# An expert-routed attention layer: last sequence in its own bank, last two sequences overlapped, first tiles' table on GpSimd

## The chip, the cores and the metric

The kernel runs on one core of a Trainium2 chip. The metric is the device time of one launch in microseconds; a lower number is better. TensorE does the matmuls, VectorE and ScalarE the elementwise work, GpSimd (POOL) small sums and indexed DMAs, SyncE (SP) the other DMAs.

## What is computed

The layer takes 16 sequences of 128 tokens with 128 channels. Each attends, with 16 heads of 8 channels, to 77 context rows; the result is added to the tokens. Then each token goes to one of 8 experts, the one with the largest router logit:

```python
x = x + tanh(g_xattn) * attention(ctx, ctx, layernorm(x), wq, wk, wv, wo)
t = layernorm(x).reshape(-1, 128)
route_prob = softmax(t @ switch_w + switch_b)
routes, scale = argmax(route_prob), max(route_prob)
y = gelu(t @ w1[routes] + b1[routes]) @ w2[routes] + b2[routes]
out = x + tanh(g_ffn) * scale * y
```

## The kernel before, in words

Each engine has a program of its own, written out by hand, with semaphores between them. The core has three stages: preparation (to some 38 us), the attention of the 16 sequences one after the other (to some 140 us), and the experts' products on 23 tiles of 128 tokens each.

**Attention.** The turns of the attention loop (line 950 on TensorE, 1324 on VectorE, 684 on ScalarE, 570 on GpSimd) are a pipeline. In turn b TensorE makes the scores of sequence b (`scores` L860, `shift_scores` L871), the value product of b-1 (`weigh_values`, L938), transpose and output product of b-2 (L883, L887) and the transposed norm and router of b-3 (L891, L924). VectorE normalises the value product (`normalise`: reciprocal L1184, attn L1186), adds the residual (L1199), takes statistics (L1205 to L1210), an inverse root by two Newton steps (L1219, L1222), the norm (L1228), and adds the router's bias (L1233). ScalarE has the exponentials and copies. All value products go to one PSUM bank, M1 (`ps1`); transpose, output product, norm and router share M0 (`ps0`). So the value product of a sequence can begin only when VectorE has normalised the one before. Three turns after the last scores (b = 16 to 18) empty the pipeline; between their steps TensorE has matmuls without a reader (`keep_clock`, L947).

**Routing.** The sequences are in groups, (0,4), (4,8), (8,10), (10,12) and (12,16). When a group's logits are there, VectorE finds the expert of each token (`group_experts`, L1254 to L1261), GpSimd sums the counts (`so_far`, L532), TensorE makes the ranks (`ranks`, L901 to L914), and VectorE the softmax scale and each token's slot (`group_scales` and `group_slots`, L1266 to L1286). GpSimd then scatters the group's rows, a sequence at a time, into a table in memory that has a part for each expert (L537).

**Tables of the tiles.** A tile is 128 rows of one expert. From the counts after 12 sequences, 5 tiles are known to be full: `early_tiles` (VectorE, L1310 to L1317, through `next_tiles` L1290 to L1305) works out the expert and the first row of each. It stands in VectorE's turn 15, behind the logits of sequence 12 and ahead of turn 16. SyncE waits for it (`early_row0`), loads the first-layer weights of tiles 0 and 1 (L430), waits for the scatters of the 12 sequences, and loads the rows (L437) of the 5 tiles and the other three weights in turn. The other 18 tiles come from a second table, made when the last group has its slots (L1365 to L1379); their weights are copied within SBUF by VectorE (L1400).

**Tiles.** For a tile TensorE transposes its rows (L1021), makes the up product (8 passes, L1034) and the down product (8 passes, L1047); ScalarE has the Gelu (L720) and, for the first five tiles, the copy of the transposed rows (L709); for the others VectorE copies them (L1407). VectorE adds bias and residual (L1415, L1424) and GpSimd scatters the result into the output (L578). TensorE's order per turn t is: transpose of t, up of t-1, down of t-2. Before the tiles ScalarE loads the table for Gelu (L711).

## Time and profile before

| | us |
|---|---|
| median of 3 runs | 202.89 |
| lowest and highest run | 201.1 and 206.8 |
| the profiled execution's own time | 201.25 |
| its span, first to last instruction | 199.5 |

The profile is of one execution. Its times count from the span's start. A row of the timeline has the start, the time from the first of its instructions to the end of the last, the engine, the line of the kernel, the operation, what it writes and reads, and in brackets how long its engine sat idle before it and what ended that.

### The profile page before, as it was taken

Reading aid. Unit: us, or ns where it says so; the run is one execution under the profiler, and the core shown is the slowest. Engines: PE = TensorE matmul, PEld = TensorE weight load, DVE = VectorE, ACT = ScalarE, POOL = GpSimd, SP = SyncE. Lnnn points to the kernel's source line nnn. Section 1 sums busy time; section 2 is a strip of 40 time slices with the busy share of each in tenths; the row PEclk is TensorE's granted clock in tenths of the full one; section 3 lists DMA queues with packets and bytes.
Section 4 is the critical chain, followed back from the end, with each engine's and each line's share of the span. In section 5 each row is a group of like instructions: output and inputs, shape, how many; then the busy total and the mean of one; then the engine's idle time right before and its main releaser. Section 6 shows DMA issues by size and latency. Waiting matters only on the chain.

```text
span 199.5 us, 4889 instructions
## 1 busy us (share of the span) xinstructions
PE 175.3 (88%) x1530; PEld 146.9 (74%) x1531; DVE 135.2 (68%) x531; ACT 87.5 (44%) x256; POOL 73.2 (37%) x122
## 2 busy tenths in 40 slices
PE   7779985999999999999999992878898899999930
PEld 3549754888888888788879882743597899999920
DVE  4879937466876886688888878253855766767430
ACT  0446564455454455445355440001465456556420
POOL 7343004732221168322563403000343354554550
PEclk9999999999999999999999996555599999999985
DMA  4779939000000002000020101661023533331000
GB/s 125 210 212 296 254 88 340 11 0 3 0 0 3 2 3 75 31 3 0 30 79 5 53 0 56 166 199 32 28 81 96 142 85 107 98 82 57 28 11 0
DMA packets 13236, 15.44 MB, mean 77 GB/s; under 512 B 2109, under 2 KB 9616, under 8 KB 13212
## 3 DMA queue, kind: packets, MB, share of 16 engines
q1 hardware_dynamic: 11708, 11.96, 21.6%
q0 software_dynamic: 1504, 3.17, 4.5%
q8 instruction: 13, 0.21, 0.5%
q14 instruction: 11, 0.09, 0.1%
HBM read 10.90 MB, written 4.68 MB: 78 GB/s over the span
## 4 chain that ended last, share of the span: by engine, by line
PE 81%; DVE 6%; ACT 4%; issue 3%; POOL 1%; DVEq 1%; ACTq 0%; POOLq 0%
PE ps L938 17%; PE ps_t L1047 10%; PE ps_t L860 10%; PE ps_e L1034 5%; PE ps_t L1034 5%; PE ps_t L871 4%; PE ps_e L844 4%; PE ps L887 4%; PE ps_t L754 2%; PE ps L883 2%; PE ps L924 2%; PE ps L891 2%; PE ps L739 2%; PE ps L793 2%; PE ps_t L770 2%
## 5 line engine op out<-in xcount | busy, mean ns | idle before, releaser
L938 PE MATMUL ps<-v_bd,probs 128*128 128x90 f32 (+2 forms) x320 | 43.2, 283 | 0.4 <-DVE rows L1199 0.4
L387 POOL TENSOR_TENSOR k_bd<-k_t,halfmask 128x512 f32<-128x512 f32 (+1 forms) x32 | 21.9, 708 | 54.8 <-PE ps_t L871 49.0
L938 PEld LDWEIGHTS ps<-v_bd,probs 128*128 128x128 f32 (+1 forms) x320 | 41.1, 203 | 0.8 <-DVE rows L1199 0.7
L675 ACT ACTIVATE probs<-ps_t 128x512 f32<-128x512 f32 (+1 forms) x48 | 23.2, 530 | 21.1 <-PE ps_t L871 21.1
L578 POOL DMA_INDIRECT out_rows<-res,tok x23 | 22.3, 970 | 24.7 <-DVE res L1424 19.8
L537 POOL DMA_INDIRECT row_table<-rows,slot_int x16 | 16.0, 1000 | 33.9 <-DVE slot_int L1286 30.8
L1047 PE MATMUL ps_t<-w_sb,hid 128*128 x184 | 24.7, 277 | 1.3 <-DVE yb L1415 0.9
L1047 PEld LDWEIGHTS ps_t<-w_sb,hid 128*128 128x128 f32 x184 | 22.4, 192 | 1.8 <-issue 1.8
L860 PE MATMUL ps_t<-q_t,k_bd 64*128 64x128 f32 (+1 forms) x320 | 22.1, 280 | 1.4 <-ACT probs L675 1.4
L860 PEld LDWEIGHTS ps_t<-q_t,k_bd 64*128 64x128 f32 (+1 forms) x320 | 18.8, 183 | 2.6 <-ACT probs L675 1.6
L1175 DVE TENSOR_REDUCE shift<-ps_e 128x12 bf16<-128x924 f32 x16 | 17.8, 1110 | 2.6 <-PE ps_e L844 2.6
L720 ACT ACTIVATE hid<-ps_e,b_sb 128x128 f32<-128x128 f32 x48 | 13.7, 368 | 10.2 <-PE ps_e L1034 7.2
L663 ACT ACTIVATE attn_t<-ps 128x128 f32<-128x128 f32 x16 | 4.4, 277 | 28.7 <-PE ps L883 28.7
L720 ACT ACTIVATE hid<-ps_t,b_sb 128x128 f32<-128x128 f32 x44 | 12.6, 370 | 8.1 <-PE ps_t L1034 8.1
L1415 DVE TENSOR_TENSOR yb<-ps_t,b_bc 128x128 f32<-128x128 f32 x23 | 6.7, 292 | 12.9 <-issue 7.0
L1034 PE MATMUL ps_e<-xg_t,w_tile 128*128 128x128 f32 x96 | 13.7, 289 | 0.4 <-ACT xg_t L709 0.4
L1034 PE MATMUL ps_t<-xg_t,w_tile 128*128 128x128 f32 x88 | 12.4, 285 | 0.9 <-DVE xg_t L1407 0.7
L1034 PEld LDWEIGHTS ps_e<-xg_t,w_tile 128*128 128x128 f32 x96 | 12.5, 203 | 0.8 <-ACT xg_t L709 0.7
L1034 PEld LDWEIGHTS ps_t<-xg_t,w_tile 128*128 128x128 f32 x88 | 11.1, 198 | 1.7 <-DVE xg_t L1407 1.1
L378 ACT ACTIVATE k_bdb<-k_bd 128x512 bf16<-128x512 f32 (+1 forms) x28 | 11.2, 450 | 0.3 <-POOL k_bd L387 0.2
L1199 DVE TENSOR_TENSOR rows<-ps,x_sb 128x128 f32<-128x128 f32 x16 | 4.7, 291 | 7.8 <-PE ps L887 7.7
L1400 DVE COPY w_tile<-w_sb 128x512 f32 x18 | 7.7, 427 | 2.9 <-issue 1.1
(195 smaller groups left out, 299.3 us busy)
## 6 DMA issues: line engine op xcount, KB each, us to landing
ctx_t<-row_table SPq DMA_DIRECT2D x23, 129.0 KB
w_sb<-in_L_ffn_w SPq DMA_DIRECT2D x1, 2048.0 KB, 8.6
w_tile<-in_L_ffn_w SPq DMA_DIRECT2D x5, 256.0 KB, 2.7
row_table<-guard SPq DMA_DIRECT2D x1, 1032.0 KB, 10.1
x_sb<-in_x SPq DMA_DIRECT2D x4, 256.0 KB, 6.0
rows<-in_ctx SPq DMA_DIRECT2D x4, 154.0 KB
b_bc<-in_L_ffn_b SPq DMA_DIRECT2D x1, 512.0 KB, 5.5
out_rows<-res,tok POOLq DMA_INDIRECT x23
```

What stands on the lines that cost most here:

```text
L378: last = act.activation(k_bdb[:, k % 2, :].rearrange("p (h l) -> p h l", h=HH)[:, :, keys], k_bd[:, k % 2, part].rearrange("p (h l) -> p h ...
L387: last = nc.gpsimd.tensor_tensor(k_bd[:, k % 2, part].rearrange("p (h l) -> p h l", h=HH), src[:, :, keys], mask[:, :, keys], ALU.mult)
L537: pool.indirect_dma_start(out=table, out_offset=bass.IndirectOffsetOnAxis(ap=slot_int[:, b:b + 1], axis=0), in_=rows[:, b, :], in_offset=None,
L578: pool.indirect_dma_start(out=out, out_offset=bass.IndirectOffsetOnAxis(ap=tok[:, t:t + 1].bitcast(U32), axis=0), in_=res[t % RING][:, :], ...
L675: act.activation(probs[0:rows_used, b % 2, c0 * P:c1 * P], bank[3 + n][0:rows_used, 0:(c1 - c0) * P], ACT.Exp, scale=SCALE).then_inc(exp_d ...
L720: last = act.activation(hid[:, t % 2, c, :], bank[2 + t % 2][:, c * P:c * P + P], ACT.Gelu_apprx_tanh, bias=b1_sb[:, bass.ds(e, 1), c])
L844: last = pe.matmul(place, q_tb[half, b, :], k_bdb[half, k % 2, h0 * L:h1 * L], start=(h0 == 0 or r == 1), stop=True, skip_group_check=True)
L860: ins = pe.matmul(chunk_place(c), k_bd[half, k % 2, cols], q_t[half, b, :], start=c in (0, 4, 8), stop=False, skip_group_check=True)
L938: last = pe.matmul(place, probs[0:m, b % 2, c * P:c * P + P], values.broadcast_to([m, times, h1 - h0, HV]), start=(c == 0), stop=(c == CH ...
L1034: last = pe.matmul(bank[2 + t % 2][:, c * P:c * P + P], w1_tile[:, t % W1_RING, c * P:c * P + P], xg_t[:, t % 2, :], start=(c == 0), stop= ...
L1047: last = pe.matmul(bank[4 + t % 2][:, 0:D], hid[:, t % 2, c, :], w2_sb[:, bass.ds(e, 1), c, :].rearrange("p a d -> p (a d)"), start=(c == ...
L1175: dve.tensor_reduce(maxima[:, :, 0:PER_BANK], ps_e[:, 0:2, 0:PER_BANK * L].rearrange("p r (h l) -> p r h l", l=L), AX, ALU.max)
```

## The change

- Sequence 15 has its value product in bank 4 and its transpose and output product in bank 5 (score banks that its exponentials have freed); the norm and router of 13 go to bank 3 and those of 15 to bank 5. The buffers of attention result, statistics and norm are doubled. The attention loops stop after turn 15, and the rest of 13, 14 and 15 is written out.
- The last group is split in (12,14) and (14,16).
- The first tiles' table is made by GpSimd: VectorE only shifts the counts. GpSimd makes running sums, scatters the first half of group (10,12), and then the experts, first rows and what the late tiles start from (`first`, with the new semaphore `rest_ready`).
- SyncE waits for the whole table and the 12 sequences' scatters, then loads rows and weights of each early tile in turn.
- The last ranks stand ahead of all tiles, without waits for weights or table. A tile's transpose stands behind the up product of the one before. ScalarE copies the rows of tiles 0 and 1 before the Gelu table is loaded.

```diff
-    GROUPS = [(0, 4), (4, 8), (8, 10), (10, 12), (12, 16)]
+    GROUPS = [(0, 4), (4, 8), (8, 10), (10, 12), (12, 14), (14, 16)]
...
+        V_PLACE = {B - 1: bank[4]}
+        O_PLACE = {B - 1: bank[5]}
+        N_PLACE = {B - 3: bank[3], B - 1: bank[5]}
...
             sp.wait_ge(early_row0, 1)
-            for t in range(2):
-                load_w1(t)
+            sp.wait_ge(early_expert, 1)
             sp.wait_ge(early_bucketed, 16 * EARLY_SEQS)
             for t in range(EARLY):
-                if t >= 2:
-                    load_w1(t)
                 load_rows(t)
+                load_w1(t)
...
+            pool.wait_ge(early_ended, 1)
+            step(pool.tensor_copy(early_n[:, :], early_full[:, :]))
+            step(pool.tensor_tensor(early_gap[:, 0:E - 1], so_far[:, 0, 1:E], early_n[:, 0:E - 1], ALU.subtract))
+            step(pool.tensor_tensor(early_run[:, 0, E // 2:], early_n[:, :], so_far[:, 0, :], ALU.subtract))
+            for n, by in enumerate((1, 2, 4)):
+                step(pool.tensor_tensor(early_run[:, (n + 1) % 2, E // 2:], early_run[:, n % 2, E // 2:],
+                                        early_run[:, n % 2, E // 2 - by:E // 2 + E - by], ALU.add))
+            scatter_half(group_ending(EARLY_SEQS - 1), 0)
...
+            step(pool.tensor_scalar(past, past, 0.0, 1.0, ALU.max, ALU.min))
...
+            pool.tensor_scalar(row0_int[:, 0:EARLY], early_own[:, :], float(P), None, ALU.mult).then_inc(early_row0, 1)
+            pool.tensor_copy(expert[:, 0:EARLY], early_sums[:, :, 0]).then_inc(early_expert, 1)
...
+            pool.tensor_tensor(first[:, :], so_far[:, 0, :], used[:, :], ALU.add).then_inc(rest_ready, 1)
+            count_group(N_G - 2)
+            scatter_half(N_G - 2, 0)
             scatter_half(N_G - 1, 0)
...
+            copy_attn(B - 2)
+            copy_norms(B - 3)
+            guess_inverse_std(B - 2)
+            copy_attn(B - 1)
+            route_exp(N_G - 2)
+            guess_inverse_std(B - 1)
+            copy_norms(B - 2)
+            copy_norms(B - 1)
+            route_exp(N_G - 1)
+            for t in range(2):
+                rows_copy(t)
             act.activation(gelu_warm[:, :], zero_col[:, :], ACT.Gelu_apprx_tanh)
...
+            pe.wait_ge(exp_done, T_BANKS * B)
+            weigh_values(B - 1, 0)
+            attn_transpose(B - 2, B - 2)
+            weigh_values(B - 1, 1)
+            project_out(B - 2)
+            weigh_values(B - 1, 2)
+            norm_transpose(B - 3, B - 3)
+            attn_transpose(B - 1, B - 1)
+            router(B - 3)
+            project_out(B - 1)
+            pe.wait_ge(x1_done, B - 1)
+            keep_clock(2)
+            norm_transpose(B - 2, B - 2)
+            keep_clock(1)
+            router(B - 2)
+            pe.wait_ge(x1_done, B)
+            norm_transpose(B - 1, B - 1)
+            keep_clock(1)
+            router(B - 1)
+            keep_clock(2)
+            ranks(N_G - 1)
+            for t in range(2):
                 rows_transpose(t)
-                if t >= 2:
-                    up(t - 1)
-                    down(t - 2)
+                up(t)
+            rows_transpose(2)
+            pe.wait_ge(ld_w2, 16)
+            pe.wait_ge(early_expert, 1)
+            down(0)
+            for t in range(2, TILES):
+                up(t)
+                if t + 1 < TILES:
+                    rows_transpose(t + 1)
+                down(t - 1)
             down(TILES - 1)
...
+            normalise(B - 2)
+            newton_step(B - 3, 0)
+            newton_step(B - 3, 1)
+            norm(B - 3, B - 3)
+            residual(B - 2, B - 2)
+            norm_stats(B - 2)
+            normalise(B - 1)
+            router_bias(B - 3)
+            group_experts(N_G - 2)
+            residual(B - 1, B - 1)
+            norm_stats(B - 1)
+            newton_step(B - 2, 0)
+            newton_step(B - 2, 1)
+            norm(B - 2, B - 2)
+            newton_step(B - 1, 0)
+            newton_step(B - 1, 1)
+            norm(B - 1, B - 1)
+            router_bias(B - 2)
+            group_slots(N_G - 2)
+            router_bias(B - 1)
+            group_experts(N_G - 1)
             group_slots(N_G - 1)
```

TensorE, the end of the attention, before: behind the value product of sequence 14 (bank `ps1`). L883 is the transpose of 14, L938 the value product of 15, L887 the output product of 14.

```order
L938 MATMUL ps1<-v_bd,probs 128x72 [waits exp_done]
L938 MATMUL ps1<-v_bd,probs 128x72
L883 MATMUL ps0<-ident,attn 128x128 [waits lg_done,attn_done]
L938 MATMUL ps1<-v_bd,probs 128x4x18 [waits exp_done]
L938 MATMUL ps1<-v_bd,probs 128x4x18
L938 MATMUL ps1<-v_bd,probs 128x5x18 x2
L887 MATMUL ps0<-wo_g,attn_t 128x128 [waits at_done]
L938 MATMUL ps1<-v_bd,probs 128x5x18 [waits exp_done,x1_done]
L938 MATMUL ps1<-v_bd,probs 128x5x18 x2
```

The same place after; L943 and L947 are the transposes and output products, L999 the value product.

```order
L999 MATMUL ps1<-v_bd,probs 128x72 [waits exp_done]
L999 MATMUL ps1<-v_bd,probs 128x72
L999 MATMUL ps_t<-v_bd,probs 128x4x18 [waits exp_done]
L999 MATMUL ps_t<-v_bd,probs 128x4x18
L999 MATMUL ps_t<-v_bd,probs 128x5x18 x2
L943 MATMUL ps0<-ident,attn 128x128 [waits lg_done,attn_done]
L999 MATMUL ps_t<-v_bd,probs 128x5x18 [waits exp_done]
L999 MATMUL ps_t<-v_bd,probs 128x5x18 x2
L999 MATMUL ps_t<-v_bd,probs 128x90
L947 MATMUL ps0<-wo_g,attn_t 128x128 [waits at_done]
L999 MATMUL ps_t<-v_bd,probs 128x72 [waits exp_done]
```

The transpose of 14 has moved behind the first part of 15's value product, which goes to another bank (`ps_t`) and so no longer waits behind it.

VectorE, between the slots of group (10,12) and the normalisation of 14, before: the end of the first tiles' table, then the reciprocal.

```order
L1305 SCALAR_TENSOR_TENSOR own_tile<-skipped,first,tile_no 128x5 [waits route_step]
L1313 TENSOR_SCALAR row_int<-own_tile 128x5 [waits route_step]
L1315 TENSOR_SCALAR taken<-tiles_end 128x8
L1316 TENSOR_TENSOR used<-taken 128x8 [waits route_step]
L1317 TENSOR_TENSOR first<-first,used 128x8 [waits route_step]
L1184 RECIPROCAL rden<-ps 128x16 [waits pv_mm,route_step]
L1186 TENSOR_TENSOR attn<-ps,rden 128x128 [waits rden_done]
```

The same place after: slots (L1354 to L1357), logits (L1302), reciprocal (L1253).

```order
L1352 TENSOR_SCALAR early_full<-early_end 128x8 [waits route_step]
L1354 TENSOR_TENSOR slot_m<-ps,onehotb 128x16
L1356 TENSOR_REDUCE slot<-slot_m 128x2 [waits route_step]
L1357 CAST slot_int<-slot 128x2 [waits route_step]
L1302 TENSOR_TENSOR logits<-ps,sbias 128x8 [waits lg_mm]
L1253 RECIPROCAL rden<-ps 128x16 [waits pv_mm]
L1255 TENSOR_TENSOR attn<-ps,rden 128x128 [waits rden_done]
```

The table's 16 instructions are gone from here but for the shift (L1352), which stands ahead of the slots.

ScalarE, from the last router exponential (L681) to the first Gelu, before:

```order
L681 ACTIVATE lexp<-lsub 128x32 [waits lsub_done]
L711 ACT_TABLE_LOAD
L711 ACTIVATE gelu_warm<-zero_col 128x1
L709 ACTIVATE xg_t<-ps_e 128x128 [waits xgt_mm,early_expert,ld_b1]
L709 ACTIVATE xg_t<-ps_e 128x128 [waits xgt_mm]
L717 TENSOR_LOAD expert
L717 ISA x2
```

And after (L732 is the exponential, L755 the row copies):

```order
L732 ACTIVATE lexp<-lsub 128x16 [waits lsub_done]
L755 ACTIVATE xg_t<-ps_e 128x128 [waits xgt_mm] x2
L772 ACT_TABLE_LOAD
L772 ACTIVATE gelu_warm<-zero_col 128x1
L777 TENSOR_LOAD expert [waits early_expert,ld_b1]
L777 ISA x2
```

Both row copies have moved ahead of the load of the Gelu table.

## Rows read from the trace of the kernel before

**Rows 1.** Windows: stretch, its length, busy us (instructions), granted clock, DMA share, GB/s.

```profile
120.15:123.85 3.70, 0.00 (x0) 0.00 (x0) 3.23 (x17) 0.00 (x0) 1.96 (x2) 0.70 0.20 71
...
121.60:145.50 23.90, 18.30 (x71) 12.43 (x73) 13.31 (x63) 4.34 (x14) 3.15 (x4) 0.50 0.35 100
...
156.00:190.00 34.00, 33.92 (x301) 33.52 (x299) 22.45 (x87) 19.80 (x70) 17.36 (x18) 1.00 0.29 82
```

**Rows 2.** Timeline, 118 to 124: start, duration, instruction, count, idle before and its releaser.

```profile
118.61 1.54 PE L938 MATMUL ps<-v_bd,probs 128*128 128x90 f32 x12
...
119.62 0.16 DVE L1233 TENSOR_TENSOR logits<-ps,sbias 128x8 f32<-128x8 f32 x1
...
123.22 0.26 DVE L1184 RECIPROCAL rden<-ps 128x16 f32<-128x16 f32 x1
...
123.85 0.47 PE L883 MATMUL ps<-ident,attn 128*128 128x128 f32 x1 [3.71 <-DVE attn L1186]
```

**Rows 3.** Timeline, VectorE's steps between 124 and 142.

```profile
124.71 0.35 DVE L1228 TENSOR_SCALAR rows<-rows,mv,rstd 128x128 f32<-128x128 f32 x1
...
126.50 0.29 DVE L1199 TENSOR_TENSOR rows<-ps,x_sb 128x128 f32<-128x128 f32 x1 [1.44 <-PE ps L887]
...
127.48 0.15 DVE L1210 TENSOR_SCALAR half_var<-mv 128x1 f32<-128x1 f32 x1
...
131.04 0.26 DVE L1184 RECIPROCAL rden<-ps 128x16 f32<-128x16 f32 x1 [0.79 <-PE ps L938]
...
139.45 0.19 DVE L1254 TENSOR_REDUCE lmax<-logits 128x4 f32<-128x32 f32 x1
...
140.34 0.19 DVE L1261 TENSOR_TENSOR onehotb<-is_max,pick 128x32 bf16<-128x32 f32 x1
...
141.74 0.17 DVE L1286 CAST slot_int<-slot 128x4 uint32<-128x4 f32 x1
```

**Rows 4.** GpSimd: a group by form, then timeline of its neighbours.

```profile
L532 POOL TENSOR_TENSOR so_far<-so_far,onehotb 128x8 bf16<-128x8 bf16 x12 | 2.4, 198 | 3.2 <-DVE onehotb L1261 2.6
...
107.05 0.47 POOL L532 TENSOR_TENSOR so_far<-so_far,onehotb 128x8 bf16<-128x8 bf16 x2
...
107.59 0.16 DVE L1210 TENSOR_SCALAR half_var<-mv 128x1 f32<-128x1 f32 x1 [0.20 <-DVE mv L1208]
...
121.81 0.97 POOL L537 DMA_INDIRECT row_table<-rows,slot_int  x1 [0.30 <-issue]
```

**Rows 5.** Timeline, SyncE's loads; last the page's issue row (KB, us to landing).

```profile
125.93 1.62 SPq L437 DMA_DIRECT2D ctx_t<-row_table  x2
...
131.60 0.34 SPq L437 DMA_DIRECT2D ctx_t<-row_table  x1
...
w_tile<-in_L_ffn_w SPq DMA_DIRECT2D x5, 256.0 KB, 2.7
```

**Rows 6.** Timeline, the first tiles, 140 to 156.

```profile
140.14 1.28 ACT L711 ACT_TABLE_LOAD   x1
...
144.27 0.28 ACT L709 ACTIVATE xg_t<-ps_e 128x128 f32<-128x128 f32 x1 [2.38 <-PE ps_e L1021]
...
146.43 1.15 PE L1047 MATMUL ps_t<-w_sb,hid 128*128 x8 [0.24 <-ACT hid L720]
...
148.69 0.29 DVE L1415 TENSOR_TENSOR yb<-ps_t,b_bc 128x128 f32<-128x128 f32 x1 [1.74 <-PE ps_t L1047]
...
155.02 0.28 DVE L1407 COPY xg_t<-ps_e 128x128 f32<-128x128 f32 x1
```

**Rows 7.** Timeline, two turns of the tile loop.

```profile
158.90 0.28 DVE L1407 COPY xg_t<-ps_e 128x128 f32<-128x128 f32 x1
...
159.18 0.27 PE L1021 MATMUL ps_e<-ident,ctx_t 128*128 128x128 f32 x1
...
160.75 0.28 DVE L1407 COPY xg_t<-ps_e 128x128 f32<-128x128 f32 x1
```

More of the change, by code:

```diff
@@ L57, in flamingo_layer @@
     LATE = TILES - EARLY
-    assert EARLY_SEQS == GROUPS[-1][0] and 0 < EARLY <= W1_RING
+    assert EARLY_SEQS in [g[1] for g in GROUPS] and 0 < EARLY <= W1_RING
     assert LATE >= -(-(NTOK - EARLY * P) // P) + E - 1
@@ L567, in keys_ahead, with step @@
                 scatter_half(group_ending(b - 5), 1)
-                scatter_half(n, 0)
-            for b in range(B + 3):
+                if b - 4 != EARLY_SEQS - 1:
+                    scatter_half(n, 0)
+            for b in range(B):
                 keys_ahead(b)
+            done = [0]
+            def step(ins):
+                ins.then_inc(early_step, 1)
+                done[0] += 1
+                pool.wait_ge(early_step, done[0])
+            pool.wait_ge(early_ended, 1)
+            step(pool.tensor_copy(early_n[:, :], early_full[:, :]))
@@ new lines, in _ @@
+            ends = early_run[:, 1, E // 2:]
+            past = early_terms[:, :, 0, :]
+            step(pool.tensor_tensor(past, tile_no[:, 1:EARLY + 1].rearrange("p (t a) -> p t a", a=1).broadcast_to([P, EARLY, E]),
+                                    ends.rearrange("p (a e) -> p a e", a=1).broadcast_to([P, EARLY, E]), ALU.subtract))
+            step(pool.tensor_scalar(past, past, 0.0, 1.0, ALU.max, ALU.min))
+            step(pool.tensor_tensor(early_terms[:, :, 1, :], past,
+                                    early_gap[:, :].rearrange("p (a e) -> p a e", a=1).broadcast_to([P, EARLY, E]), ALU.mult))
@@ new lines, in _ @@
+            for half in (4, 2):
+                step(pool.tensor_tensor(early_terms[:, :, :, 0:half], early_terms[:, :, :, 0:half],
+                                        early_terms[:, :, :, half:2 * half], ALU.add))
+            step(pool.tensor_tensor(early_sums[:, :, :], early_terms[:, :, :, 0], early_terms[:, :, :, 1], ALU.add))
+            step(pool.tensor_tensor(early_own[:, :], early_sums[:, :, 1], tile_no[:, 0:EARLY], ALU.add))
+            pool.tensor_scalar(row0_int[:, 0:EARLY], early_own[:, :], float(P), None, ALU.mult).then_inc(early_row0, 1)
@@ L700, in attention @@
                     round_keys(act, b + 2, b + 2)
-            for b in range(B + 3):
-                attention(b)
-            route_exp(N_G - 1)
             def rows_copy(t):
@@ L709, in rows_copy @@
                 act.activation(xg_t[:, t % 2, :], bank[t % 2][:, 0:P], ACT.Copy).then_inc(early_xgt_done, 1)
+            for b in range(B):
+                attention(b)
+            copy_attn(B - 2)
[9 more added lines that the diff above has]
+                rows_copy(t)
             act.activation(gelu_warm[:, :], zero_col[:, :], ACT.Gelu_apprx_tanh)
             act.wait_ge(ld_b1, 16)
-            act.wait_ge(early_expert, 1)
             def gelu(t):
@@ L879, in attn_transpose @@
                 pe.wait_ge(attn_done, b + 1)
-                if k >= 2:
+                if k >= 2 and b not in O_PLACE:
                     pe.wait_ge(lg_done, b - 1)
-                pe.transpose(M0[:, 0:P], attn[:, :], ident[:, :]).then_inc(at_mm, 1)
+                pe.transpose(O_PLACE.get(b, M0)[:, 0:P], attn[:, b % 2, :], ident[:, :]).then_inc(at_mm, 1)
             def project_out(b):
                 pe.wait_ge(at_done, b + 1)
-                pe.matmul(M0[:, 0:D], attn_t[:, :], wo_g[:, :], start=True, stop=True).then_inc(wo_mm, 1)
+                pe.matmul(O_PLACE.get(b, M0)[:, 0:D], attn_t[:, b % 2, :], wo_g[:, :], start=True, stop=True).then_inc(wo_mm, 1)
             def norm_transpose(b, k):
                 pe.wait_ge(xn2_done, b + 1)
-                pe.transpose(M0[:, 0:P], rows[:, b, D:2 * D], ident[:, :]).then_inc(x2t_mm, 1)
+                pe.transpose(N_PLACE.get(b, M0)[:, 0:P], rows[:, b, D:2 * D], ident[:, :]).then_inc(x2t_mm, 1)
             def ranks(n):
@@ L923, in router @@
                     ranks(n)
-                pe.matmul(M0[:, 0:E], xn2_t[:, :], sw_sb[:, :], start=True, stop=True).then_inc(lg_mm, 1)
+                pe.matmul(N_PLACE.get(b, M0)[:, 0:E], xn2_t[:, b % 2, :], sw_sb[:, :], start=True, stop=True).then_inc(lg_mm, 1)
             def weigh_values(b, n):
@@ L946, in keep_clock @@
                 for _ in range(n):
-                    pe.matmul(bank[3][:, :], busy_src[:, 0:P], busy_src[:, :], start=True, stop=True)
+                    pe.matmul(bank[2][:, :], busy_src[:, 0:P], busy_src[:, :], start=True, stop=True)
             def attention(b):
@@ L1008, in _ @@
             energies(0, 0)
-            for b in range(B + 3):
+            for b in range(B):
                 attention(b)
-            ranks(N_G - 1)
-            pe.wait_ge(ld_w2, 16)
-            pe.wait_ge(early_expert, 1)
             def rows_transpose(t):
@@ L1357, in _ @@
             row_max(0, 0)
-            for b in range(B + 3):
+            for b in range(B):
                 attention(b)
+            normalise(B - 2)
[19 more added lines that the diff above has]
+            group_experts(N_G - 1)
             group_slots(N_G - 1)
```

136 lines of the change are left out of this document (60 added, 76 removed).

## The prediction

> **What bounds the kernel now.** I read the windows first: busy time and granted clock of each engine, stretch by stretch. From 156 to 190 us TensorE is busy 33.92 of 34.00 us at clock 1.00: that stretch is full and the change leaves its work alone [rows 1]. Between 121.6 and 145.5 the clock is 0.50, the lower of the two levels (1.2 GHz), and just ahead of that TensorE has done nothing for 3.70 us [rows 1]. So I read that hole in the timeline. The value product of sequence 14 ends at 118.61 + 1.54 = 120.15. VectorE has the router logits of sequence 12 at 119.62, but starts the reciprocal of sequence 14 only at 123.22; the transpose behind it starts at 123.85 and names VectorE's attn as what it waited for, 3.71 us [rows 2]. Between 119.78 and 123.22 VectorE works the 16 instructions of the first tiles' table. Sequence 15 goes through the same accumulator bank, so its value product stands behind sequence 14's normalisation, and its own reciprocal starts at 131.04 [rows 3]. Then follows a chain of single steps, the last slots at 141.74 + 0.17 = 141.91 [rows 3], and behind them the tiles, whose first down product starts at 146.43 [rows 6]. Whatever comes out ahead of the tiles comes out of the total, as the tiles fill TensorE.
>
> The sum is made against the profiled execution: 201.25 us, of which the span is 199.5 and 1.75 lies outside. The median of the runs shown is 202.89, 1.64 above it.
>
> **The change part by part.** *Table to GpSimd, own bank for sequence 15.* VectorE keeps one instruction more (the shift, about 0.2) and loses the rest, so it can normalise sequence 14 at about 120.25 instead of 123.22: 3.0 us. TensorE need not idle: sequence 15's products follow at 120.15, and 12 passes cost 1.54 at the full clock [rows 2], so its three parts (20 passes) 2.6 with two small products between them. VectorE normalises 14 and norms 13 by 122.1 (123.22 to 124.71 + 0.35 is 1.84 [rows 2, 3]); the output product of 14 is there by about 122.8, its residual and statistics take 126.50 to 127.48 + 0.15, 1.13 [rows 3], and the reciprocal of 15 starts at 124.0. That is 7.0 us ahead of 131.04.
>
> *Two sequences side by side, last group split.* From 124.0 I queue VectorE's work: normalise 0.5; transpose (0.47 at the lower clock [rows 2]) and a short product, some 0.8, to the logits of 13 at 125.3 and 0.2 for them; experts of group (12,14) 139.45 to 140.34 + 0.19, 1.1 [rows 3]: 126.6; residual and statistics of 15, 1.13: 127.7; twice Newton and norm (1.84 less the normalisation's 0.5, 1.34): 130.4; logits of 14, 0.2; scales and slots of the group, 140.53 to 141.91 less the 0.2 that this spent waiting, 1.2: 131.8; logits of 15, 0.2; experts 1.1: 133.1; ranks, scales and slots 1.4: 134.5. Before it was 141.91, so 7.4. TensorE's transposes and products for 14 and 15 lie beside this queue; the splitting adds a second set of experts, scales and slots (about 2.3 in all), which is why the 7.0 hardly grows although the two sequences overlap. Matmuls that only keep the clock stand where TensorE waits anyhow.
>
> *Ports.* GpSimd's table runs beside VectorE's norms of 13 and 14. The trace has one such place: two small GpSimd sums start at 107.05 and take 0.47, and VectorE's last step of the statistics starts behind them, after 0.20 of idle time [rows 4]. Bounds for the four exposed steps: 0 and 4 x 0.20 = 0.8. I take 0.2, since most steps beside GpSimd show no such gap. The Trainium skill ("Advanced Engine Details and Errata", VectorE Performance Modes) says that VectorE's two-port modes and GpSimd's instructions block each other, which speaks against this change; by that rule the sum would hold the full 0.8, 0.6 more than mine, and no run here shows it fourfold. So far: 7.4 - 0.2 = 7.2, slots at 134.7, and the same for the start of the tiles, since the last rank products stand just ahead of both.
>
> *GpSimd's table and the loads behind it.* GpSimd starts when VectorE has the early counts, at about 119.4, just ahead of the logits at 119.62 [rows 2]. A sum of 8 columns takes 0.198 [rows 4], say 0.26 with its wait; 15 such up to the experts are 3.9, and the two scatters that stand between them 0.97 and 0.30 each [rows 4], 2.5: ready at 125.8. The scatters end some 2.3 earlier and land at about the same time (before, the second ended at 122.78 and SyncE's first row load stood at 125.93 [rows 4, 5]). SyncE now waits for all of it before any weight load, then alternates rows and weights; a pair of loads took 1.62, of which one is 0.34, so 1.28 per load, and a weight tile lands in 2.7 [rows 5]. First weights: 125.8 + 0.7 + 1.3 + 2.7 = 130.5, needed when the tiles begin, about 134.7; the fifth 8 x 1.28 later, 140.7, needed four turns later, above 142. Cost 0, hidden by VectorE's queue; the cover is gone once the table is later than 130.0. Behind the table on GpSimd stand the sums and scatters of group (12,14), wanted from 131.8 on, and VectorE waits for the rest of the table (what is left for the late tiles) behind its last slots: 0 both. Bounds for one table step: 0.2 by the sums, 1.0 by GpSimd's scatter [rows 4]; the steps have 5 to 80 columns, so I stay near the first.
>
> *First tiles.* ScalarE now copies the rows of tiles 0 and 1 before it loads the Gelu table. Before, the load (1.28) stood at 140.14, ahead of the tiles, and the second copy at 144.27 was the last thing before the Gelu [rows 6]. Now the load lies between that copy and the Gelu: 1.28 less the little that waited, 1.2 later for the first down product, if the clock is at the lower level there again; at the full clock the two up products end so much sooner that it costs 0. I take 1.2, as the hole ahead of the tiles is still there. Then VectorE's first tile sum came at 148.69, 2.26 after its product began, though that one took 1.15 [rows 6]; 1.1 are unexplained. Bounds: all of it comes back or none; I take 0.5 saved. From there to the copy for tile 5 at 155.02 [rows 6] it is VectorE's own queue, 6.33, the same instructions in the same order. Its rows come from two scatters after the last slots instead of four, so they are not late. The new place of a tile's transpose, behind the up product instead of ahead of it, changes no work: 0, with a bound in the rivals.
>
> Sum: -7.2 + 1.2 - 0.5 = -6.5, so 194.75 on the profiled execution's scale and 196.4 on the median's. The three runs lie from 0.15 below to 5.5 above the profiled one; I forecast 195.2.
>
> **The rivals.** *The clock stays up.* TensorE fell to the lower level in the 3.70 hole, and was back only after the tiles had begun [rows 1]. If the sequence 15 products and the filler keep it at 2.4 GHz, the table load costs nothing and the 1.1 come back: -7.4 - 1.1 = -8.5, 192.75. Against it: by my own queue TensorE still waits over 2 us for the norm of 14. The Trainium skill ("TensorE: Matmul & The Clock Gate", Part 1) has the slow clock as the default and steady work as what lifts it; the trace agrees with its fall at the hole, and by that rule this rival needs a fuller TensorE than I see.
>
> *The table comes late.* At 0.75 for a table step the 15 steps take 7.4 more: ready at 133.2, first weights at 137.9, 3.2 later than needed: 198.0. With the ports at their bound on top, 198.6. For it: none of these forms runs on GpSimd in the trace. Against it: 0.198 for the nearest one.
>
> *The tile loop gets slower than before.* The transpose of tile t+1 now stands behind the up product of t, and its copy on VectorE must be done 1.0 later instead of a whole turn later. Before, a transpose at 159.18 was copied at 160.75, a lag of 1.57 [rows 7]. A turn of TensorE is 17 matmul records, and 301 of them in 34.00 us make it 1.92 [rows 1]; an up product is about half of it. If that lag stays, up products come 0.9 + 1.57 + 0.33 = 2.80 apart, 0.88 x 18 tiles = 16 more: 211. From a lag of 1.05 on (0.36 x 18 = 6.5) the gain is eaten. Against it: VectorE's turn is 160.75 - 158.90 = 1.85, under TensorE's [rows 7], and what VectorE does ahead of the copy waits for a product that is then already done, so the lag should shrink to about 0.3.
>
> **How the numbers follow.** Forecast (193.5 to 197.5) 0.64; clock up 0.12; table late or VectorE's queue longer 0.19; tile loop slower 0.05. The range goes from 192.0 to 199.5: from the clock rival with a little margin, over the late table with half of the median's 1.64. About 2% is what a measurement of this kernel tells from no change, so under 198.8 counts as faster: 0.64 + 0.12 + half of 0.19 is 0.85; same 0.11 (the other half and a little of the last); slower 0.04.
>
> **What would show it.** Right: no hole on TensorE near 120 to 124; the reciprocal of 15 near 124; last slots near 134.5; first weights landed ahead of the first up product; the table load between the second row copy and the first Gelu; a tile's turn still 1.92. Wrong: the first up product waiting for a weight load (table late), turns above 2.0 with TensorE waiting for VectorE's row copy, or the slots later than 138.

## The result, and the profile after

The changed kernel takes 194.68 us (median of 10 runs, 193.03 to 199.61), the kernel before 201.88 (10 runs, 200.32 to 206.80). The ratio is 0.9626, 95% interval 0.9567 to 0.9685: 3.7% faster. The forecast was 195.2. Some executions of either kernel take a few per cent longer at a lower clock; the medians count them, the ratios here and below do not.

Its profiled execution took 197.62 (span 195.9). In it TensorE's clock dropped twice in stages that the change leaves alone, which put everything from there on 5.03 later: VectorE's reciprocal of sequence 13 starts at 119.47 where it was 114.44, the value product of 14 at 123.64 where it was 118.61 [rows 2]. So that stages can be compared, every time below that is called *on the scale of before* has such a shift taken off.

Timeline of the changed kernel, the place of [rows 2] and on to the last slots (start, duration, instruction, count, idle before and releaser):

```profile
123.64 1.54 PE L999 MATMUL ps<-v_bd,probs 128*128 128x90 f32 x12
...
125.02 1.07 PE L999 MATMUL ps_t<-v_bd,probs 128*128 128x72 f32 x8
...
125.22 0.26 DVE L1253 RECIPROCAL rden<-ps 128x16 f32<-128x16 f32 x1 [0.33 <-PE ps L999]
...
125.93 0.27 PE L943 MATMUL ps<-ident,attn 128*128 128x128 f32 x1
...
126.04 1.02 PE L999 MATMUL ps_t<-v_bd,probs 128*128 128x90 f32 x8
...
127.15 0.56 PE L999 MATMUL ps_t<-v_bd,probs 104*128 104x72 f32 x4
...
128.40 0.25 DVE L1253 RECIPROCAL rden<-ps_t 128x16 f32<-128x16 f32 x1
...
133.11 0.48 PE L951 MATMUL ps<-ident,rows 128*128 128x128 f32 x1 [2.47 <-DVE rows L1297]
...
136.81 1.09 POOL L547 DMA_INDIRECT row_table<-rows,slot_int  x1 [3.55 <-DVE slot_int L1357]
...
137.45 0.42 DVE L1339 TENSOR_SCALAR rows<-lsum,tanhs 128x2 f32<-128x2 f32 x1
...
138.32 0.17 DVE L1357 CAST slot_int<-slot 128x2 uint32<-128x2 f32 x1
```

The hole of 3.71 is gone: sequence 15's products (ps_t, the own bank) follow 14's at once, the transpose of 14's result (125.93) no longer stands idle, and VectorE normalises 14 at 125.22, which is 120.19 on the scale of before, where it was 123.22 [rows 2]. Sequence 15 follows at 123.37 instead of 131.04, the last slots end at 133.46 instead of 141.91 [rows 3]. TensorE's longest wait in this stretch now is 2.47, for the norm of 14.

Windows of the changed kernel; the first two are the stretches of [rows 1] moved by 5.03, the third is the time at the lower clock, the last a full stretch of the tile loop:

```profile
125.18:128.88 3.70, 2.65 (x25) 2.45 (x23) 2.95 (x13) 0.85 (x3) 2.37 (x5) 1.00 0.12 40
126.63:150.53 23.90, 18.30 (x107) 13.85 (x108) 16.94 (x82) 9.63 (x32) 10.87 (x22) 0.71 0.49 136
131.06:144.71 13.65, 10.09 (x44) 6.83 (x44) 10.48 (x52) 5.16 (x16) 5.76 (x13) 0.50 0.55 156
152.00:186.00 34.00, 33.97 (x301) 33.85 (x302) 23.21 (x89) 19.52 (x69) 17.62 (x18) 1.00 0.27 78
```

In the 3.70 where TensorE did nothing it is now busy 2.65 at clock 1.00. The lower level comes 4.4 later and lasts 13.65 instead of 23.9 [rows 1]; in a second profile, below, it comes 2.8 later and lasts 17.07. The tile loop is what it was: 301 records in 34.00.

GpSimd's table and the loads behind it; the last row is the page's issue row:

```profile
124.41 0.19 POOL L593 CAST early_n<-early_full 128x8 f32<-128x8 int32 x1 [4.34 <-DVE early_full L1352]
...
126.80 1.01 POOL L547 DMA_INDIRECT row_table<-rows,slot_int  x1 [0.80 <-POOL early_run L599]
...
131.74 0.19 POOL L616 CAST expert<-early_sums 128x5 int32<-128x5 f32 x1
...
132.98 0.36 SPq L447 DMA_DIRECT2D ctx_t<-row_table  x1
...
134.12 0.36 SPq L440 DMA_DIRECT2D w_tile<-in_L_ffn_w  x1
...
w_tile<-in_L_ffn_w SPq DMA_DIRECT2D x5, 256.0 KB, 2.9
```

The table is ready at 131.93, the first weights by their issue and the 2.9 at 137.0. The first tiles, and two turns of the loop:

```profile
137.87 0.28 ACT L755 ACTIVATE xg_t<-ps_e 128x128 f32<-128x128 f32 x1 [1.10 <-issue]
...
138.19 2.07 PE L1079 MATMUL ps_e<-xg_t,w_tile 128*128 128x128 f32 x8 [0.37 <-ACT xg_t L755]
...
140.81 1.28 ACT L772 ACT_TABLE_LOAD   x1
...
143.48 1.73 PE L1092 MATMUL ps_t<-w_sb,hid 128*128 x8 [0.35 <-ACT hid L780]
...
145.37 0.29 DVE L1492 TENSOR_TENSOR yb<-ps_t,b_bc 128x128 f32<-128x128 f32 x1 [1.87 <-PE ps_t L1092]
...
151.69 0.28 DVE L1484 COPY xg_t<-ps_e 128x128 f32<-128x128 f32 x1
...
156.86 0.27 PE L1066 MATMUL ps_e<-ident,ctx_t 128*128 128x128 f32 x1
...
157.41 0.28 DVE L1484 COPY xg_t<-ps_e 128x128 f32<-128x128 f32 x1
```

The first up product waits for the row copy, not for weights, and the Gelu table is loaded behind the second copy, as expected. The first down product waits 0.35 for the Gelu. A transpose's copy comes 0.55 behind it, not 1.57 [rows 7].

### The profile page after: what moved, and what is told of

Its sections match the earlier page's. It is cut to its first block, busy times and chain, and to the rows that moved or that the text cites. A ratio compares the mean times of both kernels' runs of the same rounds, so it can differ in the third digit from the quotient of the medians.

```text
span 195.9 us, 4898 instructions
## 1 busy us (share of the span) xinstructions
PE 174.1 (89%) x1523; PEld 147.8 (75%) x1524; DVE 134.2 (69%) x527; ACT 88.4 (45%) x257; POOL 78.1 (40%) x144
## 4 chain that ended last, share of the span: by engine, by line
PE 82%; DVE 6%; issue 4%; ACT 4%; POOL 1%; ACTq 0%; DVEq 0%; POOLq 0%
PE ps L999 18%; PE ps_t L920 11%; PE ps_t L1092 10%; PE ps_e L1079 6%; PE ps_t L1079 5%; PE ps_t L931 4%; PE ps_e L904 4%; PE ps L947 3%; PE ps_t L814 2%; PE ps_t L830 2%; PE ps L951 2%; PE ps L943 2%; PE ps L853 2%; PE ps_e L820 2%; PE ps L984 2%
## 5 line engine op out<-in xcount | busy, mean ns | idle before, releaser
L999 PE MATMUL ps<-v_bd,probs 128*128 128x90 f32 (+1 forms) x300 | 40.3, 283 | 0.0
L999 PEld LDWEIGHTS ps<-v_bd,probs 128*128 128x128 f32 x300 | 38.5, 203 | 0.2
L1092 PE MATMUL ps_t<-w_sb,hid 128*128 x184 | 25.3, 281 | 1.0 <-DVE yb L1492 0.5
L920 PE MATMUL ps_t<-q_t,k_bd 64*128 64x128 f32 (+1 forms) x320 | 23.6, 293 | 1.4 <-ACT probs L726 1.4
L1092 PEld LDWEIGHTS ps_t<-w_sb,hid 128*128 128x128 f32 x184 | 22.9, 196 | 2.0 <-issue 2.0
L920 PEld LDWEIGHTS ps_t<-q_t,k_bd 64*128 64x128 f32 (+1 forms) x320 | 20.0, 194 | 2.7 <-ACT probs L726 1.6
L547 POOL DMA_INDIRECT row_table<-rows,slot_int x16 | 16.2, 1012 | 12.8 <-DVE slot_int L1357 8.9
L1492 DVE TENSOR_TENSOR yb<-ps_t,b_bc 128x128 f32<-128x128 f32 x23 | 6.7, 292 | 11.6 <-issue 5.9
L1079 PE MATMUL ps_t<-xg_t,w_tile 128*128 128x128 f32 x88 | 13.0, 294 | 0.9 <-DVE xg_t L1484 0.5
L904 PE MATMUL ps_e<-k_bdb,q_tb 64*128 64x154 bf16 (+1 forms) x64 | 9.1, 317 | 0.3 <-PE ps_e L904 0.3
## 6 DMA issues: line engine op xcount, KB each, us to landing
row_table<-guard SPq DMA_DIRECT2D x1, 1032.0 KB, 10.5
```

Of the source, the lines that this page charges most:

```text
L547: pool.indirect_dma_start(out=table, out_offset=bass.IndirectOffsetOnAxis(ap=slot_int[:, b:b + 1], axis=0), in_=rows[:, b, :], in_offset=None,
L904: last = pe.matmul(place, q_tb[half, b, :], k_bdb[half, k % 2, h0 * L:h1 * L], start=(h0 == 0 or r == 1), stop=True, skip_group_check=True)
L920: ins = pe.matmul(chunk_place(c), k_bd[half, k % 2, cols], q_t[half, b, :], start=c in (0, 4, 8), stop=False, skip_group_check=True)
L999: last = pe.matmul(place, probs[0:m, b % 2, c * P:c * P + P], values.broadcast_to([m, times, h1 - h0, HV]), start=(c == 0), stop=(c == CH ...
L1079: last = pe.matmul(bank[2 + t % 2][:, c * P:c * P + P], w1_tile[:, t % W1_RING, c * P:c * P + P], xg_t[:, t % 2, :], start=(c == 0), stop= ...
L1092: last = pe.matmul(bank[4 + t % 2][:, 0:D], hid[:, t % 2, c, :], w2_sb[:, bass.ds(e, 1), c, :].rearrange("p a d -> p (a d)"), start=(c == ...
```

## The experiments

All twelve start from the changed kernel. The question was which of the prediction's terms carry the gain, and which zeros are zeros because something hides them. The table has each run's median and its ratio to the kernel before as timed beside it, with the 95% interval; then, from its profile and on the scale of before, VectorE's reciprocal of 15, the end of the last slots, the first up product, the first down product, tile 5's row copy and the end of the span.

| kernel | median | ratio | recip. 15 | slots | up | down | copy 5 | end |
|---|---|---|---|---|---|---|---|---|
| before | 201.88 | 1 | 131.04 | 141.91 | 141.94 | 146.43 | 155.02 | 199.50 |
| changed | 194.68 | 0.963 (0.957 to 0.969) | 123.37 | 133.46 | 133.16 | 138.45 | 146.66 | 190.87 |
| changed, again | 193.42 | 0.961 (0.956 to 0.966) | 123.37 | 133.46 | 133.17 | 139.04 | 147.60 | 191.78 |
| table on VectorE | 196.67 | 0.979 (0.973 to 0.985) | 126.75 | 136.97 | 136.77 | 142.05 | 150.90 | 195.62 |
| shared bank | 193.38 | 0.962 (0.956 to 0.968) | 124.25 | 134.32 | 134.02 | 139.31 | 146.95 | 191.16 |
| one last group | 194.38 | 0.964 (0.952 to 0.976) | 123.37 | 132.98 | 132.92 | 138.21 | 146.12 | 191.69 |
| transpose ahead | 192.72 | 0.960 (0.953 to 0.966) | 123.36 | 133.45 | 133.16 | 138.99 | 147.39 | 191.29 |
| Gelu load first | 192.73 | 0.958 (0.950 to 0.965) | 123.34 | 133.43 | 133.44 | 138.39 | 146.80 | 191.03 |
| table + 8 steps | 195.13 | 0.967 (0.957 to 0.978) | 123.35 | 133.52 | 133.88 | 139.83 | 148.69 | 193.23 |
| table + 24 steps | 200.02 | 0.992 (0.987 to 0.997) | 123.36 | 135.45 | 138.08 | 144.60 | 153.16 | 197.67 |
| weights first | 194.78 | 0.968 (0.960 to 0.976) | 123.38 | 133.46 | 133.66 | 138.94 | 146.58 | 191.17 |
| more filler | 194.09 | 0.960 (0.952 to 0.968) | 123.36 | 133.09 | 132.62 | 138.63 | 147.29 | 191.58 |
| filler, weights, Gelu | 192.50 | 0.955 (0.948 to 0.962) | 123.36 | 133.08 | 133.39 | 138.13 | 146.56 | 190.77 |
| filler, copied weights | 193.43 | 0.963 (0.956 to 0.970) | 123.34 | 133.42 | 133.44 | 138.37 | 146.76 | 191.34 |

**The changed kernel once more**, for a second profile.

> The changed kernel itself, once more, beside the kernel before on the same chip. Every account expects the same gain, 7 to 8 us (193 to 194), and, from VectorE's reciprocal of sequence 13 on, the same stretch as in the changed kernel's first profile: reciprocal of 15 8.9 later, the last slots 19.0 later, the first down product 24.0, tile 5's row copy 32.2, the last tile's sum 69.0, each within 0.4. If the granted clock rises at another place among the first tiles, the later of these move with it.

Up to the first up product the two profiles agree within 0.01. The later part is 0.9 longer in the second, and there the clock fell at 124.46 instead of 126.03 and rose at 141.53 instead of 139.68: differences under 1 us behind that point are no finding in what follows.

**The table back on VectorE.**

```diff
-            pool.wait_ge(early_ended, 1)
-            step(pool.tensor_copy(early_n[:, :], early_full[:, :]))
...
+                if b - 3 == EARLY_SEQS:
+                    early_tiles()
...
```

> The changed kernel, but the first tiles' table stands on VectorE again, between the router logits of sequence 12 and the normalisation of sequence 14, as before; GpSimd keeps only its scatters. Theory (VectorE's queue sets the start of the tiles): the 16 instructions from 119.78 to 123.22 of the kernel before, 3.4 us, go back into the one queue that the end hangs on, so the time is 3.0 to 3.6 above that of the changed kernel, about 196.7 where that has 193.4. Rival (the own bank carries the gain, the table is hidden beside sequence 15's value products): at most 0.8 more, 193.4 to 194.2. Rival (the clock carries it): TensorE's hole is back and the lower level lasts some 10 us longer, as in the kernel before; then most of the 7.5 us goes back, 199 or more.

```profile
124.39 0.17 DVE L1357 TENSOR_TENSOR first<-first,used 128x8 f32<-128x8 f32 x1
...
124.59 0.26 DVE L1224 RECIPROCAL rden<-ps 128x16 f32<-128x16 f32 x1
...
125.23 0.33 PE L914 MATMUL ps<-ident,attn 128*128 128x128 f32 x1 [2.81 <-DVE attn L1226]
```

The normalisation of 14 stands behind the table's last step again, 3.02 later than in the changed kernel, and the last slots 3.51 later. The time is 3.25 above the changed kernel's 193.42, 3.3 to 3.6 by the ratios. The first theory holds: of the gain, 3.0 to 3.6 is VectorE's queue freed of the table.

**Sequence 15 in the shared bank.**

```diff
-        V_PLACE = {B - 1: bank[4]}
+        V_PLACE = {}
...
-            weigh_values(B - 1, 0)
             attn_transpose(B - 2, B - 2)
+            weigh_values(B - 1, 0)
```

> The changed kernel, but sequence 15's value product goes through the bank that all others use, so it stands behind the normalisation of sequence 14. Theory, by the changed kernel's own trace: the product of 15 would start after the transpose of sequence 14's result, 1.2 us later than now, and end about 0.9 after the place where VectorE now comes to its reciprocal, so 0.9 to 1.2 above the changed kernel, about 194.4 where that has 193.4. Rival (the bank and the table gain separately, 3.0 the table and 4.0 the bank, as the prediction's step from 131.04 to 124.0 can be read): 4 us above, 197.4. Rival (VectorE is late for it anyway): nothing, 193.4.

The reciprocal of 15 and the slots are 0.88 and 0.86 later, as the first theory had it; the end moves by less than the two profiles of the changed kernel differ. The rival of 4 us is out. The bank is worth 0.9 up to the tiles. What remains of the 8.45 at the slots, 8.45 - 3.51 - 0.86 = 4.1, was not run by itself. It holds the new order, in which the last two sequences no longer wait for each other, and also what table and bank do only together. One part of it can be read: the value product of 15, which before stood behind the hole, at the lower clock.

```profile
124.12 1.85 PE L938 MATMUL ps<-v_bd,probs 128*128 128x72 f32 x8
...
126.85 2.02 PE L938 MATMUL ps<-v_bd,probs 128*128 128x90 f32 x8 [0.38 <-DVE rows L1199]
...
129.89 1.11 PE L938 MATMUL ps<-v_bd,probs 104*128 104x72 f32 x4
```

Before, its three parts take 4.98; in the changed kernel, at clock 1.00, the same three take 1.07 + 1.02 + 0.56 = 2.65 (first timeline). How much of these 2.3 reaches the slots was not tested.

**One last group.**

```diff
-    GROUPS = [(0, 4), (4, 8), (8, 10), (10, 12), (12, 14), (14, 16)]
+    GROUPS = [(0, 4), (4, 8), (8, 10), (10, 12), (12, 16)]
...
-            group_experts(N_G - 2)
...
-            group_slots(N_G - 2)
...
```

> The changed kernel with the last four sequences as one group again (12 to 16), so VectorE has one set of experts, scales and slots less and GpSimd's last four scatters all stand behind the last slots. Theory (the prediction's step: the second set is 2.3 on VectorE's queue): the last slots 2 earlier, the time 1.5 to 2 lower unless the four scatters then come too late for tile 5. Rival (by the changed kernel's trace VectorE did the first set while it would have waited for the products of 15 anyway): the last slots move by 0.4 at most, and the time stays within 0.6 of 193.4. Rival (the scatters decide): tile 5 waits for its rows, 1 or more above 193.4.

The last scale in this run:

```profile
131.51 0.23 DVE L1337 TENSOR_SCALAR rows<-lsum,tanhs 128x4 f32<-128x4 f32 x1
```

The slots end 0.48 earlier, not 2, and nothing of it is left at the end. Most of the second set of experts and slots stands where VectorE would have waited anyhow. Of the 0.48, 0.19 is the last scale: it takes 0.23 here and 0.42 in the changed kernel, where a scatter of GpSimd starts 0.64 ahead of it (136.81 in the first timeline).

**The next tile's transpose ahead of the up product, and the Gelu table load first.**

```diff
             for t in range(2, TILES):
-                up(t)
                 if t + 1 < TILES:
                     rows_transpose(t + 1)
+                up(t)
                 down(t - 1)
```

> The changed kernel, but from tile 3 on the transpose of the next tile's rows stands ahead of the up product of this one instead of behind it. Theory (the order changes no work, TensorE is full either way): within 0.6 of the changed kernel, 192.8 to 194.0, a tile's turn 1.9 in both. Rival (the lag of VectorE's row copy shows): TensorE waits for the copy in the changed kernel, 0.3 or more a turn over 18 turns, so this one is over 5 us faster, 188. Rival (the new order is what frees VectorE's queue): this one is slower by 0.2 a turn or more, 197.

```diff
+            act.activation(gelu_warm[:, :], zero_col[:, :], ACT.Gelu_apprx_tanh)
             for t in range(2):
                 rows_copy(t)
-            act.activation(gelu_warm[:, :], zero_col[:, :], ACT.Gelu_apprx_tanh)
```

> The changed kernel, but ScalarE loads the Gelu table before the two row copies, as before, not behind them. Theory (the prediction's term of 1.2): the first down product starts 1.2 earlier and the time is 1.2 lower, about 192.2 where the changed kernel has 193.4. Rival (the second up product ends at the same place anyway, and the load now holds up the first row copy): the first down product moves by 0.5 at most either way, 192.9 to 193.9.

Both are within 0.7 of the changed kernel's 193.42. With the Gelu load first, the first up product is 0.27 later and the first down product 0.06 and 0.65 earlier than in the two profiles of the changed kernel: nearer the rival's 0.5 at most than the term of 1.2. Between the slots and the first down product stand two up products of 2.07 each at the lower clock, with or without the load.

**GpSimd's table later, by 8 and by 24 steps.**

```diff
             pool.wait_ge(early_ended, 1)
+            for _ in range(24):
+                step(pool.tensor_copy(early_n[:, :], early_full[:, :]))
             step(pool.tensor_copy(early_n[:, :], early_full[:, :]))
```

> The changed kernel with 8 more copies of 8 columns at the start of GpSimd's table, each waiting for the one before (some 0.27 each by the table's own steps, 2.2 in all). Theory (cover as the changed kernel's trace has it: the first weights land at about 137.0 by their issue at 134.12 and the page's 2.9, the first up product starts at 138.19, so 1.2 is hidden): the first up product waits for its weights, 1.0 late, 194.4 where the changed kernel has 193.4. Rival (the prediction's cover, gone once the table is later than 130.0 on its scale): the table is ready at 126.9 there, 3.1 is hidden, nothing is lost: 193.4. Rival (GpSimd's steps hold VectorE up): the last slots move too, by 0.3 or more, with the weights landed in time.

> The same with 24 copies, 6.5 in all. Theory (1.2 hidden): the first up product is 5.3 late, 198.7. Rival (3.1 hidden): 3.4 late, 196.8. By either, TensorE waits for the weights, not for the row copies, and VectorE's last slots stay where they are. Rival (ports): 24 more GpSimd steps beside VectorE's norms, experts and slots make these longer by up to 0.2 each, the last slots 1 or more later.

With 8 steps, two up products that wait for their weights:

```profile
133.75 2.05 PE L1081 MATMUL ps_e<-xg_t,w_tile 128*128 128x128 f32 x8 [1.01 <-DMA w_tile<-in_L_ffn_w]
...
137.34 2.05 PE L1081 MATMUL ps_t<-xg_t,w_tile 128*128 128x128 f32 x8 [0.97 <-DMA w_tile<-in_L_ffn_w]
```

With 24, the last ranks wait for GpSimd's sums, which stand behind its table:

```profile
139.16 0.48 POOL L542 TENSOR_TENSOR so_far<-so_far,onehotb 128x8 bf16<-128x8 bf16 x2
...
139.78 0.17 PE L963 MATMUL ps<-onehotb,before 128*128 128x16 bf16 x1 [2.75 <-POOL so_far L542]
...
140.19 0.17 DVE L1356 TENSOR_TENSOR slot_m<-ps,onehotb 128x16 f32<-128x16 f32 x1 [2.24 <-PE ps L976]
```

The table came 2.01 and 6.08 later (by the end of its row numbers), the first up product 0.72 and 4.92: 1.2 to 1.3 was hidden there, as the first theory said. Further on little or none of that room is left: tile 5's copy is 1.1 to 2.0 and 5.6 to 6.5 later than in the two profiles of the changed kernel. No theory had the slots move by 2.0 with 24 steps for the reason that the rows show: the sums that the prediction names behind the table, wanted here before the last ranks. It is not the ports: of VectorE's 49 instructions from the reciprocal of 14 to the last scale, 48 take as long as in the changed kernel within 0.04, and the 49th is shorter.

**Weights of two tiles first; more filler; both, with the Gelu load first.**

```diff
+            for t in range(2):
+                load_w1(t)
             sp.wait_ge(early_bucketed, 16 * EARLY_SEQS)
             for t in range(EARLY):
+                if t >= 2:
+                    load_w1(t)
                 load_rows(t)
-                load_w1(t)
```

> The changed kernel, but SyncE issues the weights of tiles 0 and 1 ahead of all row loads, as before. Theory (loads run 1.2 ahead of TensorE at the lower clock, whichever comes first): nothing moves by more than 0.4, 193 to 194. Rival (the first row load then lands after the place where TensorE transposes it, as it is issued 2.2 later): the first down product 0.5 to 1 later, 194 to 194.5. Rival (the weights of tile 1 hold up the first tiles): 1 lower, 192.4.

```diff
+            keep_clock(5)
             attn_transpose(B - 1, B - 1)
...
-            keep_clock(2)
+            keep_clock(10)
             norm_transpose(B - 2, B - 2)
...
```

> The changed kernel with 25 instead of 6 of the matmuls that only keep TensorE busy, all where it waits ahead of the tiles: 5 ahead of the transpose of sequence 15's result, 10 ahead of the transpose of 14's norm, 2 and 2 after the two norms' transposes, 6 ahead of the last ranks. Theory (the lower level between 131 and 145 costs the first tiles, and comes from the holes ahead of it): the granted clock stays 1.00 through the first tiles, two up products take 1.0 instead of 2.07 each, the first down product comes about 2 earlier: 191 where the changed kernel has 193.4. Rival (the clock falls all the same): the filler then takes 0.4 to 0.5 a pass, the norm's transpose waits for it, and the time is 1 to 3 higher, 195 to 196. Rival (what the up products gain is lost again in the wait for ScalarE's Gelu table load): within 0.6.

> The same, with the 25 filling matmuls and with ScalarE's Gelu table load ahead of the first row copy: what a kernel needs that wants the first tiles at the full clock. Theory (with more filler alone the gain at the full clock was lost in one wait of 2.1 ahead of the second up product and in the Gelu load): both are gone, the granted clock stays 1.00 through the first tiles, the first down product comes 2 earlier, 191.4. Rival (the clock falls anyway, since the first tiles keep TensorE waiting for copies): within 0.6 of 193.4, the lower level somewhere between 136 and 150. Rival (rows come too late): above 194.

Weights first only moved the wait to the rows (the first up product 0.5 later, the first down product between those of the changed kernel's two profiles). Filler alone kept the clock at 1.00 until 136.32 on the scale of before; then it fell among the first tiles, and the time is that of the changed kernel. With all three, the clock stayed up to the end of the tiles. That kernel's window over the stretch of [rows 1], within 0.1, and two of its waits:

```profile
126.70:150.60 23.90, 18.15 (x123) 12.64 (x123) 17.04 (x81) 9.34 (x31) 11.06 (x22) 1.00 0.50 137
...
137.72 0.33 PE L1069 MATMUL ps_e<-ident,ctx_t 128*128 128x128 f32 x1 [0.61 <-DMA ctx_t<-row_table]
...
146.18 0.33 PE L1069 MATMUL ps_e<-ident,ctx_t 128*128 128x128 f32 x1 [0.97 <-DMA ctx_t<-row_table]
```

So the lower level was not what the 2 us of the theory took it for: at 1.00 through the first tiles, the end is only 0.1 to 1.0 earlier than in the changed kernel's two profiles, as TensorE then waits for the rows, as the two rows show, and between these waits for ScalarE. At 192.50 it has the lowest median of all. Its ratio is 0.6 to 0.8% under those of the changed kernel, 1.3 to 1.6 us, but the intervals overlap, and three things were changed at once.

**Filler, and the first two tiles' weights copied by GpSimd.**

```diff
                 load_rows(t)
-                load_w1(t)
+                if t >= 2:
+                    load_w1(t)
...
+            for t in range(2):
+                e = pool.value_load(expert[0:1, t:t + 1], min_val=0, max_val=E - 1)
+                pool.tensor_copy(w1_tile[:, t, :], w1_sb[:, bass.ds(e, 1), :].rearrange("p a f -> p (a f)")
+                                 ).then_inc(w1_early[t], 16)
             scatter_half(N_G - 2, 0)
...
```

> The changed kernel with the 25 filling matmuls and the Gelu table load ahead of the first row copy, and with the weights of tiles 0 and 1 copied by GpSimd out of the copy of all weights that lies on the chip, behind its table, where it otherwise waits 3.2 for the slots; SyncE is left with eight loads, rows of tile 0 first. Theory (with the clock at 1.00 the stream of ten loads, 1.1 to 1.5 each, paces the first tiles: TensorE waited 0.61 for the rows of tile 0 and 0.97 for those of tile 3): both waits go, the first down product comes 2 earlier than with weights first and filler (136 on the scale of the kernel before), tile 5's copy 2 to 3 earlier, 190 where that kernel's undisturbed runs have 192.1. Rival (VectorE's list of late tiles and masks sets the first sums): tile 5's copy moves by less than 1, 191.5 to 192.5. Rival (GpSimd's copies hold up its scatters or VectorE): the late rows come later than now, 192.5 or more.

```profile
128.76 0.73 DVE L1305 TENSOR_SCALAR rows<-rows,mv,rstd 128x128 f32<-128x128 f32 x1
...
128.81 1.31 POOL L628 COPY w_tile<-w_sb 128x512 f32 x2 [0.76 <-issue]
...
133.30 1.16 PE L1086 MATMUL ps_e<-xg_t,w_tile 128*128 128x128 f32 x8 [0.83 <-ACT xg_t L762]
...
136.15 2.07 PE L1086 MATMUL ps_t<-xg_t,w_tile 128*128 128x128 f32 x8 [1.58 <-ACT xg_t L762]
```

The waits for rows are gone and the first two up products wait for ScalarE's row copies instead. Beside the two copies of GpSimd VectorE's norm of 15 takes 0.73 instead of 0.35, the slots end 0.34 later than with filler and weights first, the clock fell at 135.61 on the scale of before after all, and the time is the changed kernel's. Why the clock fell here and not in the run before was not settled, so what the loads alone cost at the full clock stays open too.

## Why the prediction was right

Its sum was -6.5. On its own scale the profiles give 190.87 - 199.50 = -8.6 and -7.7; the ratio of the timed runs gives about -7.5 of 201. So the sum was 1 to 2 us short. That the forecast of 195.2 is only 0.5 above the median is in part luck, as it was set between two scales, at 194.75 and 196.4. Step by step, with the two profiles of the changed kernel:

| step of the prediction | predicted | measured |
|---|---|---|
| normalise 14 | 120.25 | 120.19 |
| reciprocal of 15 | 124.0 | 123.37 |
| from there to the last slots | 10.5 + 0.2 | 10.09 |
| last slots | -7.2 | -8.45 |
| slots to first down product | +1.2 | +0.47 and +1.06 |
| first down product to first tile sum | -0.5 | -0.37 and -0.04 |
| first tile sum to tile 5's copy, 6.33 | 0 | 6.32 and 6.34 |
| tile 5's copy to the end | 0 | -0.27 and -0.30 |

*VectorE's queue* was the right mechanism for the table: its steps, taken off the queue, come out of the total almost whole, as the table moved back shows (3.51 at the slots, 3.25 in the time). Its size is what was off, by 1.25: 0.63 in the reciprocal of 15, 0.41 in the steps from there to the slots, each rounded up, and the 0.2 for the ports. The prediction's "7.0" for table and bank together was near (7.67), but at the reciprocal of 15 the runs give 3.38 for the table and 0.88 for the bank; the other 3.4 was not run by itself. The queue does not explain every step: "splitting adds about 2.3" is 0.48 by the run with one group, since the wait for sequence 15's products covers most of it.

*The ports.* The 0.2 was looked for beside the table's small steps, and those cost nothing. The one instruction that differs is the last scale, 0.42 (its row is in the first timeline) against 0.23 with 24 steps, where no scatter of GpSimd stands beside it. The run with one group and the kernel before have no scatter there either, and 0.23; in the other eleven profiles a scatter starts 0.64 to 0.66 ahead of it, and it takes 0.33 to 0.43. So the 0.2 of the sum is there, but beside a scatter, where it was not looked for. No run changed the scatter alone. The 0.8 that the rule of the Trainium skill gave ("Advanced Engine Details and Errata", VectorE Performance Modes) is not borne out by those steps; beside GpSimd's two copies of 128x512 the trace of the run with copied weights does agree with it, 0.73 for 0.35.

*GpSimd's table* was ready at 126.90 on the scale of before, 1.1 later than 125.8: a step takes 0.28 to 0.45 with its wait, not 0.26, and 0.80 stands ahead of the first scatter. Its cost was 0, as said, but "the cover is gone once the table is later than 130.0" is wrong by about 2: the two delays show 1.2 to 1.3 of cover from 126.9 on, so the bound is about 128.1. The slots came 1.2 sooner than in the sum, and the first row load stood 1.05 behind the table, not 0.7. The 1.28 for a load came out by luck: it is the length of a row of two loads less one, but in that row the second load starts only 1.10 behind the first; the ten loads of the changed kernel stand 1.29 apart in the mean.

*The Gelu load's 1.2* has the right sign and is too large: moved ahead, the load gives back 0.03 to 0.62 between slots and first down product. What mostly lies there is two up products at the lower clock.

*Clock.* The forecast kept the lower level for the first tiles, and it was there, though for 13.65 and 17.07 instead of 23.9. The rival "the clock stays up" was priced at 2.0 more than the forecast; the run that held it at 1.00 gives 0.1 to 1.0 in the profiles and 1.3 to 1.6 by the ratios, which is not clear of noise. TensorE then waits for the rows of the first tiles and for ScalarE; which of them sets the pace was not settled. The late table and the slower tile loop did not happen.

## What to carry to other kernels

When an engine's queue sets the end, look for work in it whose result is wanted later and give it to an engine that waits there; price it by the queue's length, then ask how much room the result now has, since here 1.2 us more on GpSimd was free at the first up product and what came on top cost its full length there. Where TensorE runs at the lower clock in a stretch of waits, find what comes next before paying for filler: here TensorE waited for rows and copies instead, and the full clock was worth 0.1 to 1.6 us, by profile or by ratio.

## What was not expected of the hardware

Twenty-four more GpSimd steps of 8 columns lengthened none of 49 VectorE instructions by more than 0.04, while two of its copies of 512 columns doubled one of 128 columns (0.73 for 0.35), and the last scale of 2 columns takes 0.42 for 0.23 where a scatter starts 0.64 ahead of it. SyncE's ten loads of 129 and 256 KB stand 0.9 to 2.2 apart, 11.6 from the first (132.98) to the last (144.58) in the changed kernel and 12.1 in the run at clock 1.00 (132.99 to 145.06): 2.6 and 2.7 for a tile's pair, longer than a tile's turn of 1.9.
